# Four tiles of the next batch's first strip inside the result phase, the fourth neighbour block behind the next batch's maxima, and four maxima banks

### What is the reference?

```python
Q = (x @ Wq.T + bq).reshape(B, 100, 32, 16)
K = (ctx @ Wk.T + bk).reshape(B, 1444, 32, 16)
V = (ctx @ Wv.T + bv).reshape(B, 1444, 32, 16)
scores = where(mask, einsum('blhd,bvhd->bhlv', Q, K) / 4, -inf)
a = einsum('bhlv,bvhd->blhd', softmax(scores), V).reshape(B, 100, 512)
points = layernorm(x + a @ Wo.T + bo) * ln_g + ln_b

sq = sum(ctx * ctx, axis=1)
d2 = sq[:, :, None] + sq[:, None, :] - 2.0 * einsum('bdn,bdm->bnm', ctx, ctx)
_, idx = top_k(-d2, 8)
for i in range(4):
    p = leaky_relu(points, 0.01)
    g = gather(p, idx)                       # the 8 neighbours of each column
    c = einsum('oi,bin->bon', side[i], p)
    gn = einsum('oi,bikn->bokn', side[i], g)
    points = (c + gn.sum(axis=2)) / 9 + points
```

### What was edited?

TensorE runs four of the twelve tiles of the next batch's first strip inside `finish`: one behind the turning of the result, one behind the query product, two behind the output product. The rest of the strips is put in a new order (the last three tiles of strips 0 and 1 come late) and is cut into eleven parts by given shares. The value product and the turned high part of the context move from bank psK0 (now held by the strip) to psA, the maxima banks become psS0, psB, psS1, psG1, and the turned low part, in psB, is made behind the first third of the key product, once the maxima of the tile before are done. On VectorE the neighbour blocks go in the order 2, 1, 3, 0, and block 0 is handled in `tile_maxima` of the next batch, behind the start of the graph. The building of the tail operands (`stack_tail`) moves ahead of the first `graph_lo`, and the masked high queries (`query_leads_diag`) behind it.

```diff
--- before.py
+++ after.py
@@ -141,14 +141,25 @@
 
 
 
-        work = [(k, i) for k in range(KC) for i in range(TILES)]
+        AHEAD = 4
+        LAST_LOAD = TILES - QC
+        work = ([(0, i) for i in range(AHEAD, LAST_LOAD)] + [(1, i) for i in range(LAST_LOAD)]
+                + [(k, i) for k in range(2) for i in range(LAST_LOAD, TILES)] + [(k, i) for k in range(2, KC) for i in range(TILES)])
         cost = [KC - k for k, i in work]
-        n_parts = 2 * BLOCKS + 1
-        parts = [[] for _ in range(n_parts)]
+        SHARES = (4, 4, 2, 2, 2) + (4,) * (2 * BLOCKS - 2)
+        parts = [[] for _ in SHARES]
         for j, (k, i) in enumerate(work):
-            parts[(sum(cost[:j]) * 2 + cost[j]) * n_parts // (2 * sum(cost))].append((k, i))
-        strip_parts = [[(k, min(i for kk, i in part if kk == k), max(i for kk, i in part if kk == k) + 1)
-                        for k in sorted({k for k, i in part})] for part in parts]
+            middle = (sum(cost[:j]) * 2 + cost[j]) * sum(SHARES)
+            parts[sum(middle >= 2 * sum(cost) * sum(SHARES[:m + 1]) for m in range(len(SHARES)))].append((k, i))
+        def runs(part):
+
+            heads = [j for j, (k, i) in enumerate(part) if j == 0 or part[j - 1] != (k, i - 1)]
+            return [(*part[j], part[e - 1][1] + 1) for j, e in zip(heads, [*heads[1:], len(part)])]
+
+        GRAPH_U = {1: 0, 5: 1, 7: 2, 9: 3}
+        GRAPH_R = {4: 0, 6: 1, 8: 2, 10: 3}
+        ADJACENCY = {2: 0, 3: 1}
+        strip_parts = [runs(part) for part in parts]
 
 
         def bank(name):
@@ -160,7 +171,8 @@
         q_bank = psG[0]
         strip_banks = [psK[0], psS[1]]
         adj_banks = [psB, psS[0]]
-        a_banks = [*psS, psA, psG[1]]
+        a_banks = [psS[0], psB, psS[1], psG[1]]
+        v_bank = psA
         s_banks = [*psS, psA]
         turned_banks = [psS[0], psA]
         w_banks = [psA, psB, psS[0], psK[1], *psG]
@@ -278,7 +290,7 @@
         rstd_ready = sem("rstd_ready")
 
         LN_STEPS = 4
-        NEAR_ORDER = (2, 1, 0, 3)
+        NEAR_ORDER = (2, 1, 3, 0)
         RESULT_AT = 2
         MIRROR_HOME = {1: (1, 3 * P), 2: (0, 0), 3: (1, 0)}
 
@@ -616,7 +628,7 @@
                     sc.wait_ge(v_done, before + s)
                     for part in range(2):
                         sc.wait_ge(act_turned, (before + s) * 2 + part + 1)
-                        sc.activation(actT[part][:].rearrange("p t n -> p (t n)"), (psK[0], psB)[part][:, 0:D // 2].bitcast(F16),
+                        sc.activation(actT[part][:].rearrange("p t n -> p (t n)"), (v_bank, psB)[part][:, 0:D // 2].bitcast(F16),
                                       ACT.Copy).then_inc(actT_ready, 1)
 
                     sc.wait_ge(a_done, (before + s) * NG)
@@ -632,7 +644,7 @@
                                       psK[1][half_rows(e), :].rearrange("p (t n) -> p t n", n=P),
                                       ACT.Copy, scale=QK_UP / W_UP).then_inc(k_hi_ready, 1)
                     sc.wait_ge(v_done, before + s + 1)
-                    sc.activation(v_stash[:, bass.ds(s, 1), :].rearrange("p t n -> p (t n)"), psK[0][:], ACT.Copy,
+                    sc.activation(v_stash[:, bass.ds(s, 1), :].rearrange("p t n -> p (t n)"), v_bank[:], ACT.Copy,
                                   scale=1.0 / W_UP).then_inc(v_ready, 1)
                 if not last:
                     split_queries(b + 1)
@@ -645,12 +657,10 @@
                         for k, i0, i1 in part:
                             if i1 == TILES:
                                 strip_out(b, k)
-                        if j == 1:
-                            adjacency(b - 1, 0)
-                        if j % 2 == 1:
-                            graph(b - 1, j // 2)
-                        if j == 1:
-                            adjacency(b - 1, 1)
+                        if j in ADJACENCY:
+                            adjacency(b - 1, ADJACENCY[j])
+                        if j in GRAPH_U:
+                            graph(b - 1, GRAPH_U[j])
                 sc.wait_ge(sq_done, b + 1)
                 sc.activation(sq_half[:], psA[:], ACT.Copy).then_inc(sq_ready, 1)
                 with sc.Fori(0, n) as s:
@@ -839,6 +849,31 @@
             query_rests(0)
             query_rests_diag(0)
 
+            def near_difference(b, at):
+
+                i = NEAR_ORDER[at]
+                lower = i * P
+                if i:
+                    v.wait_ge(mirror_done, b * 2 + (1 if i == 2 else 2))
+                    g, o = MIRROR_HOME[i]
+                    v.tensor_tensor(near[:, 0:lower], psG[g][:, o:o + lower], sq_half[:, 0:lower], ALU.subtract)
+                v.wait_ge(strip_ready, b * KC + i + 1)
+                v.tensor_tensor(near[:, lower:D], strips[i][:], sq_half[:, lower:D], ALU.subtract).then_inc(near_ready, 1)
+
+            def near_marks(b, at):
+
+                i = NEAR_ORDER[at]
+                v.wait_ge(near_ready, b * KC + at + 1)
+                carried(v)
+                v.max(near8[:], near[:]).then_inc(near8_ready, 1)
+                v.wait_ge(near8_ready, b * KC + at + 1)
+                carried(v)
+                v.match_replace(marked[:], near8[:], near[:], TAKEN).then_inc(marked_ready, 1)
+                v.wait_ge(marked_ready, b * KC + at + 1)
+
+                v.scalar_tensor_tensor(adj[:, i, :], marked[:], TAKEN, ident_wide[:, D - P - i * P:2 * D - P - i * P],
+                                       ALU.is_equal, ALU.add).then_inc(adj_ready, 1)
+
             def tile_maxima(b, tiles, first, last):
 
                 n, before = tiles
@@ -866,12 +901,14 @@
                     v.tensor_tensor(row_max[:], row_max[:], tile_max[:], ALU.max).then_inc(row_max_ready, 1)
                 if not first:
                     graph_start(b - 1)
-                    query_leads_diag(b)
+                    near_difference(b - 1, KC - 1)
+                    near_marks(b - 1, KC - 1)
+                    stack_tail(b)
                 for k in range(BLOCKS):
                     if not first:
                         graph_lo(b - 1, k)
                     if k == 0 and not first:
-                        stack_tail(b)
+                        query_leads_diag(b)
                     if k == 1 and not first:
                         query_rests(b)
                     if k == 2 and not first:
@@ -911,30 +948,15 @@
                 if not first:
                     v.wait_ge(adjT_done, b * KC)
                 v.wait_ge(sq_ready, b + 1)
-                for at, i in enumerate(NEAR_ORDER):
-                    lower = i * P
+                for at in range(KC if last else KC - 1):
                     if at == RESULT_AT and not last:
 
                         result()
                         tiles = tiles_of(v, b + 1)
-                    if i:
-                        v.wait_ge(mirror_done, b * 2 + (1 if i == 2 else 2))
-                        g, o = MIRROR_HOME[i]
-                        v.tensor_tensor(near[:, 0:lower], psG[g][:, o:o + lower], sq_half[:, 0:lower], ALU.subtract)
-                    v.wait_ge(strip_ready, b * KC + i + 1)
-                    v.tensor_tensor(near[:, lower:D], strips[i][:], sq_half[:, lower:D], ALU.subtract).then_inc(near_ready, 1)
+                    near_difference(b, at)
                     if at == RESULT_AT and not last:
                         result_rests()
-                    v.wait_ge(near_ready, b * KC + at + 1)
-                    carried(v)
-                    v.max(near8[:], near[:]).then_inc(near8_ready, 1)
-                    v.wait_ge(near8_ready, b * KC + at + 1)
-                    carried(v)
-                    v.match_replace(marked[:], near8[:], near[:], TAKEN).then_inc(marked_ready, 1)
-                    v.wait_ge(marked_ready, b * KC + at + 1)
-
-                    v.scalar_tensor_tensor(adj[:, i, :], marked[:], TAKEN, ident_wide[:, D - P - i * P:2 * D - P - i * P],
-                                           ALU.is_equal, ALU.add).then_inc(adj_ready, 1)
+                    near_marks(b, at)
                 if last:
                     result()
                     result_rests()
@@ -1163,27 +1185,34 @@
                     if not first:
 
                         pe.wait_ge(pv_ready, b * 2)
+                        pe.wait_ge(ctxn32_ready, b * 2)
 
                     pe.wait_ge(lo_ready, b * TILES + n)
 
                     pe.wait_ge(v_ready, at)
-                    for part, parts in enumerate((ctx_hi, ctx_lo)):
-                        dst = (psK[0], psB)[part][:, 0:D // 2].bitcast(F16)
+                    def context_turned(part):
+
+                        dst = (v_bank, psB)[part][:, 0:D // 2].bitcast(F16)
                         for t in range(KC):
                             last = nc.tensor.transpose(dst[:, t * P:t * P + P],
-                                                       parts[:, bass.ds(s * -1 + (TILES - 1), 1), t * P:t * P + P].rearrange("p s n -> p (s n)"), ident_16[:])
```

(35 more changed lines are left out.)

### What did one profiled run look like?

The page is one execution under the profiler, slowest core; times in us unless marked ns, Lnnn a source line. Parts: engine busy times, 40 slices in busy tenths (PEclk is TensorE's granted clock), DMA queues, the critical chain, the costliest instruction groups (busy, mean ns, idle before and its releaser), DMA issues.

```text
span 568.0 us, 14794 instructions
## 1 busy us (share of the span) xinstructions
PE 521.9 (92%) x5384; PEld 382.0 (67%) x5385; DVE 400.0 (70%) x851; ACT 237.6 (42%) x445; POOL 218.1 (38%) x297
## 2 busy tenths in 40 slices
PE   5698889999999999999999999999999998999866
PEld 1487766667678677666776677667766777767555
DVE  4757765966877754498589858985898589655644
ACT  3346447312755216742174217421742175313521
POOL 7000127624661011764276427642764276101000
PEclk9799979999999999999999999999999999999969
DMA  8940003030303000303040304030303030000000
GB/s 257 343 128 2 1 2 109 31 112 16 110 29 111 0 0 14 108 29 111 0 122 29 111 0 122 29 111 0 122 29 111 0 122 16 1 1 14 2 0 15
DMA packets 18659, 35.08 MB, mean 62 GB/s; under 512 B 1660, under 2 KB 1760, under 8 KB 18636
## 3 DMA queue, kind: packets, MB, share of 16 engines
q1 hardware_dynamic: 18636, 34.78, 19.0%
HBM read 33.14 MB, written 1.64 MB: 61 GB/s over the span
## 4 chain that ended last, share of the span: by engine, by line
PE 65%; DVE 18%; issue 11%; DVEq 2%; DMA 1%; SPq 1%; POOL 1%; ACT 1%; POOLq 0%; ACTq 0%
PE psK L1079 11%; PE psS L1079 10%; PE psB L1060 9%; PE psA L1048 5%; PE psS L1286 4%; DVE tile_max L854 4%; DVE q_max L808 4%; PE psK L1298 3%; PE psK L1191 3%; PE psK L1200 2%; PE psS L1290 2%; DVE marked L933 2%; PE psA L1252 1%; PE psA L1286 1%; PE psS L1221 1%
## 5 line engine op out<-in xcount | busy, mean ns | idle before, releaser
L438 POOL TENSOR_TENSOR ctx_lo<-ctx,ctx_hi 128x256 f16<-128x256 f32 x168 | 127.3, 793 | 28.5 <-ACT ctx_hi L533 28.5
L494 POOL TENSOR_TENSOR diag<-strip,ident_half 128x128 f32<-128x128 f32 x32 | 17.8, 562 | 149.6 <-ACT strip L558 149.6
L566 ACT ACTIVATE u_hi<-psA 128x400 f16<-128x400 f32 x28 | 14.1, 504 | 95.8 <-PE psA L1048 95.7
L1079 PE MATMUL psK<-ctx_hi 128*128 128x256 f16 (+1 forms) x165 | 53.2, 322 | 0.2
L1079 PE MATMUL psK<-ctx_hi,ctx_lo 128*128 128x256 f16 (+1 forms) x165 | 53.2, 322 | 0.0
L1079 PE MATMUL psK<-ctx_lo,ctx_hi 128*128 128x256 f16 (+1 forms) x165 | 53.1, 322 | 0.0
L792 DVE TENSOR_TENSOR u_lo<-psA,u_hi 128x400 f16<-128x400 f32 x28 | 16.1, 575 | 47.3 <-ACT u_hi L566 47.3
L663 ACT ACTIVATE probs<-psS,mask_cur 128x400 f32<-128x400 f32 x72 | 40.0, 595 | 12.6 <-PE psS L1290 12.6
L1079 PE MATMUL psS<-ctx_hi 128*128 128x128 f16 (+1 forms) x176 | 44.1, 274 | 0.0
L1079 PE MATMUL psS<-ctx_lo,ctx_hi 128*128 128x128 f16 (+1 forms) x176 | 43.9, 273 | 0.0
L1079 PE MATMUL psS<-ctx_hi,ctx_lo 128*128 128x128 f16 (+1 forms) x176 | 43.8, 272 | 0.0
(11 more groups left out here) (290 smaller groups left out, 1357.3 us busy)
## 6 DMA issues: line engine op xcount, KB each, us to landing
ctx<-in_ctx SPq DMA_DIRECT2D x23, 768.0 KB, 4.7
ctx<-in_ctx SPq DMA_DIRECT2D x7, 512.0 KB
xq<-in_x SPq DMA_DIRECT2D x8, 200.0 KB
xr<-in_x SPq DMA_DIRECT2D x8, 200.0 KB
out<-pts SPq DMA_DIRECT2D x8, 200.0 KB
ctx<-in_ctx SPq DMA_DIRECT2D x21, 72.0 KB
k_stash<-in_L_xattn_Wq SPq DMA_DIRECT2D x1, 1024.0 KB, 8.9
k_stash<-in_L_xattn_Wk SPq DMA_DIRECT2D x1, 1024.0 KB, 11.2
```

Source lines behind the costliest of these rows:

```text
L438: piece = pool.tensor_tensor(ctx_lo[0:rows, i + t, cols], landing(c, o)[0:rows, t, cols], ctx_hi[0:rows, i + t, cols], ALU.subtract)
L494: pool.tensor_tensor(diag[:, i * P:i * P + P], strips[i][:, 0:P], ident_half[:], ALU.mult).then_inc(diag_ready, 1)
L1079: last = nc.tensor.matmul(strip_banks[k % 2][:, 0:D - k * P], left[:, c, k * P:k * P + P], right[:, c, k * P:D], start=i + j == 0, stop=False)
```

### What were the times without the change?

| | us |
|---|---|
| median of 3 runs | 569.44 |
| lowest, highest | 568.96, 571.96 |
| the profiled execution's own time | 569.8 |
| its span in the profile | 568.0 |
| PE busy | 521.9 (92%) |
| VectorE (DVE) busy | 400.0 (70%) |
| ScalarE (ACT) busy | 237.6 (42%) |
| GpSimd (POOL) busy | 218.1 (38%) |
| stretch 290 to 347, one batch: PE, DVE, ACT, POOL busy | 54.75, 44.28, 22.95, 29.87 |

### What happened to the run time?

The kernel now needs 3.4% more time.

The changed kernel takes 590.6 us (median of 4 runs, 587.96 to 591.07) beside 570.7 us for the kernel before in the same comparison: a ratio of 1.034, with a 95% interval from 1.030 to 1.039. It is 19.9 us slower. The profiled executions have spans of 568.0 and 589.2 us.

The account below looks back on a forecast made before the run. It took VectorE to end the result and maxima phases, TensorE the strips and graph rounds. Seven batches at +0.8 to +1.0 us give about +6, the maxima wait some 1: 569.4 + 7 = 576 us, range 565 to 582.

Parts of the forecast that it names:

- TensorE's first product with the neighbour matrix (`graph_r`) waits for its operand from VectorE (`u_lo`), which the block and the tail operands hold up.: Behind the maxima: u_lo moves 4.5 us, from 315.4 to 319.9, so the first graph_r starts some 3 us later.
- The masked queries don't come forward with the block, because they wait for ScalarE's split.: Result phase: removing the 3.0 us block gains less, since the split, ending at 298.6, is delayed 0.4 us by strip tiles.
- The layer norm and the maxima start 0.5 us earlier.: Behind the masked queries: with the split at about 299.0, layer norm and maxima start only 0.5 us earlier.
- Less strip work behind the first graph_r gives 2.3 us back.: Behind the first graph_r: 66 units of strip cost remain instead of 80, 2.3 us less, leaving +0.7 to +1.0 per batch.
- The wait at a further tile of a batch costs 1 us in all.: Before the low part: waiting for all maxima adds some 1 us where a batch has two tiles.

### Why was the prediction wrong?

The main cause of the 19.9 us is the fourth neighbour block behind the maxima. With that block alone put back into the result phase, and the rest of the change kept, the kernel took 577.3 us, 13.3 us less than 590.6; with that block alone moved in the old kernel it took 599.0 us, 28.1 us more than 570.9. TensorE's transposes of the neighbour matrix (`adj`) need all four blocks of it, and TensorE stood still for 1.7 us in front of them in a steady batch, 10.2 us in seven waits. The banks are the second cause: the bank change alone cost 3.0 us.

The forecast was slower, 576 us with a range from 565 to 582. The direction held, the size was a third (6.6 us of 19.9), and the time lies outside the range. Times inside a batch are counted below from VectorE's first reciprocal of the result phase, in a steady batch. Step by step:

- **TensorE's first product with the neighbour matrix (`graph_r`) waits for its operand from VectorE (`u_lo`), which the block and the tail operands hold up.** This is the step that failed. graph_r started 29.65 us after the reciprocal, 3.4 us later than before (26.21), where 3.3 us were forecast, but for another reason. u_lo began 3.7 us later and not 4.5 (the tail operands took 1.85 us instead of 3.4), and it was done 0.8 us before graph_r started. What held TensorE up was the block itself, in front of the transposes of adj, and before that 1.2 us for `lre`, the rectified points that VectorE makes behind the maxima. I had counted that wait for adj nowhere, so it is luck that the delay came out nearly right. With the tail operands put back behind u_lo the kernel took 592.1 us, and its batches without a dip of the clock 58.80 us, as with them ahead. With the block put back graph_r started 28.16 us after the reciprocal, there behind a wait of 0.34 us for u_lo, and a batch took 57.3 us instead of 58.8: of the 3.4 us the block made 1.5, and by just so much it lengthened the batch.
- **The masked queries don't come forward with the block, because they wait for ScalarE's split.** Right for the changed kernel: VectorE idled 2.82 us in front of them, and with the block back in that place they started 8.68 us after the reciprocal instead of 8.61. Before the change it was 8.65. With the block alone moved in the old kernel they did come forward, to 7.84; in the changed kernel the split ended 0.8 us later (8.58 against 7.76), where I had allowed 0.4.
- **The layer norm and the maxima start 0.5 us earlier.** The layer norm did start earlier, by 0.3 us (11.31 us after the reciprocal against 11.60). The maxima started later, at 14.92 against 14.60, since VectorE now waited 0.53 us for TensorE's first score group. That group began 1.8 us later (14.45 against 12.66), most of it behind the four strip tiles: without them it began at 12.92 and the first maximum came at 13.98, so the tiles cost 0.9 us here. The step had left TensorE out.
- **Less strip work behind the first graph_r gives 2.3 us back.** Too much: of the 3.4 us by which it was late, the last round's addition was still 1.9 us late (it started 50.49 us after the reciprocal against 48.63), so about 1.6 us came back. A wait of 0.34 us for u_lo in the second round is part of the missing 0.7 us. With 0.8 to 1.0 us per batch expected and 1.8 us measured (58.8 us against 56.95), seven batches give nearly 13 us instead of 6.
- **The wait at a further tile of a batch costs 1 us in all.** Since the turned low part of the context lies in a maxima bank, it waits for the maxima of the tile before. Mis-sized: it cost 1.4 us from one row_max to the next (10.9 us against 9.5), at one such tile of batch 0 and two of batch 2, 4.3 us in the trace; at the second tile of batch 7 it took 10.9 us in both kernels. With the bank change alone the kernel lost 3.0 us.
- **The clock was left out.** The periods of two batches were 60.4 and 60.5 us instead of 58.8, so 3.3 us in all. In both the granted clock was below full (0.94 and 0.89 over the strip stretch), while it was 1.00 in the other five strip stretches. In one of the two, TensorE's timeline shows matmuls of 384 columns start 0.32 us apart from 386.7 us on, and 0.16 us apart from 389.3 us on, behind waits of 1.2 and 1.7 us.

These terms make 12.8 us for the steady loss (7 times 1.83), 4.3 and 3.3. The last stretch of the kernel, which the change does not touch, took 1.3 us more (35.1 against 33.8), at a clock of 0.80 against 0.85; together that is 21.7 us, beside a span that is 21.2 us longer. Batches 2 and 7 lost 1.2 us each and not 1.83, and the start with the first batch lost 0.5 us more. The 1.3 us are not shown to come from the change: with only VectorE's order of two groups put back, which leaves the last stretch as it was, it took 31.5 us at a clock of 0.95, and over all seven traces 31.5 to 35.1 us.

### What carries over to other kernels?

Before work is moved behind a later mark, ask for each of its results who needs it first. Here the move freed an engine that then waited for something else, and put its result in front of a reader that had until then found it ready 13 us early (299.6 against 312.95). A long wait of TensorE can cost more than its length, since the clock may fall behind it. A PSUM bank that two steps of a loop come to share must be priced in the iterations that follow each other without a pause, not only in the usual case of one. And a delay that was forecast in the right size is no proof of its cause: only the kernel with the block put back, and the one with the tail operands put back, told the two apart.

### What did the runs show of the hardware?

- **A wait of TensorE brought the lower clock in some batches and not in others; the longest ones brought it always.** Each trace is one execution and has seven strip stretches (the strips with the graph rounds between them). With the block alone moved in the old kernel, waits of 2.7 to 3.6 us for adj came before a stretch under full clock in all seven (0.95 in six, 0.90 in one). With the whole change, at waits of up to 1.2 and 1.7 us in the same place, it was two of seven, and three of seven when VectorE had the tail operands behind u_lo again. With the four strip tiles taken out of the result phase again (waits of up to 1.5 and 0.4 us) it was none, and with the block put back there (up to 1.2 us) one of seven; so among these shorter waits the longer one did not bring it more often. In the kernel before and with the bank change alone, where no wait there was longer than 0.2 us, it was none. A dip cost 1.2 to 2.1 us of a batch's period. In the second dip of the whole change the clock fell behind the wait for lre, ahead of that for adj:

```profile
442.96 1.27 PE L1070 MATMUL psA<-sideT,lre 100*128 100x100 f32 x8 [1.20 <-DVE lre L795]
444.02 0.53 PE L1101 MATMUL psS<-ctx_hi 128*128 128x384 f16 x1
444.35 0.53 PE L1101 MATMUL psS<-ctx_lo,ctx_hi 128*128 128x384 f16 x1
...
446.26 0.61 PE L1061 MATMUL psB<-ident,adj 128*128 128x128 f16 x4 [1.07 <-DVE adj L874]
```

  The two levels are 2.4 and 1.2 GHz: a matmul of 512 columns started 0.21 us after the last one at the first and 0.43 us at the second. The Trainium skill, TensorE: Matmul & The Clock Gate, Part 1, gives 215.7 and 426.7 ns for these; the traces agree.
- **The same VectorE operations took up to four times as long beside a working GpSimd.** `tail_left` took 0.34 us in the whole change, where it ran at 326.95 us, and 1.01 us before and 1.34 us with the fourth block back in the result phase. GpSimd worked in the last two and stood still in the first. The timeline of VectorE with the block back there, and then that of GpSimd in the same kernel:

```profile
319.77 1.34 DVE L736 TENSOR_SCALAR tail_left<-ctx_lo,rests 108x512 f16<-108x512 f16 x1 [0.56 <-POOL ctx_lo L450]
321.04 1.24 DVE L736 TENSOR_SCALAR tail_right<-ctx_lo,rests 108x512 f16<-108x512 f16 x1
```

```profile
319.70 1.26 POOL L498 TENSOR_TENSOR xr<-xr,bo_rows 100x512 f32<-100x512 f32 x1
320.93 1.20 POOL L486 TENSOR_TENSOR xq_lo<-xq,xq_hi 100x512 f16<-100x512 f32 x1
```

  The VectorE operation ends 0.15 us behind the end of the GpSimd operation that overlaps it (321.11 and 320.96, then 322.28 and 322.13), which looks as if it stood behind it rather than ran slower. The Trainium skill, SBUF — State Buffer, Who interferes with whom, calls this an exclusive lock on a port pair that the two engines share. The trace fits that, though 0.15 us is less than the 0.34 us that the operation takes alone. The moved block seems to have met it too: its last operation, with two inputs in SBUF, took 1.23 us behind the maxima, from 325.80 us on, where a GpSimd operation ran until 326.47, and the same operation for another block took 0.69 us (305.61) in the result phase, where GpSimd stood still.
